# First unit's q split on GpSimd, wide maxima by one transfer, paired scores in units 4 and 7

## The edit

Unit 0's q is split by GpSimd and its k by VectorE, which first computes both rotations, k's in tiles of its own (slices of `hidden`); k's parts count on a semaphore of their own. For wide units `maxT` has its rows in the order (part, head, query tile), and one transfer goes from it into `q_aug`; attention units keep the way through device memory. In units 4 and 7, exp and max steps are put at even places, two at a time. The loads of pieces 1 to 3 of the first `q_aug` wait for piece 0 to land rather than for k's store. All tables of places are replaced by one for each unit, and HOLD and MAX_LATE have other values.

```diff
-VECTOR_SPLITS = {0}
+VECTOR_SPLITS = {(0, 1)}
+TOGETHER_UNITS = {4, 7}
...
-PREP_FIRST = {"norm_stats": [1], "norm_apply": [6], "x_transpose": [12], "qk_project": [13, 29],
-              "qk_split": [27, 33], "v_project": [28], "stack": [29, 35]}
+PREP_0 = {"norm_stats": [6], "norm_apply": [11], "x_transpose": [16], "qk_project": [25, 27], "qk_split": [25, 34],
+          "v_project": [31], "stack": [38, 43]}
...
-MAX_LATE = [39, 33, 23, 14, 16, 18, 22, 24, 25, 21, 15, 18, 14]
+MAX_LATE = [40, 33, 23, 18, 16, 17, 22, 24, 25, 21, 15, 15, 13]
...
-HOLD = {"x_transpose": 29, "qk_project": 37, "v_project": 32, "heads_transpose": 41, "out_project": 23,
-        "x1_transpose": 32, "logits": 29, "shared_out": 23, "expert": 33, "max_rows": 23, "heads_out": 27,
-        "mlp_up": 22, "max_scores": 25, "exp_scores": 19}
+HOLD = {"x_transpose": 29, "qk_project": 25, "v_project": 20, "heads_transpose": 32, "out_project": 17,
+        "x1_transpose": 26, "logits": 23, "shared_out": 29, "expert": 27, "max_rows": 17, "heads_out": 27,
+        "mlp_up": 28, "max_scores": 25, "exp_scores": 19}
...
-    if u and (is_ffn(u) != is_ffn(u - 1) or u in MAX_PAIRS):
+    if u and (is_ffn(u) != is_ffn(u - 1) or u - 1 in TOGETHER_UNITS or u in MAX_PAIRS):
         m += 1 - m % 2
-    return start + m * (end - start) // TILES
+    return together(start + m * (end - start) // TILES)
+
+
+def together(place):
+
+    return place - place % 2 if place // TILES in TOGETHER_UNITS else place
...
-            put(i, "exp_scores", i // TILES, i % TILES // 4, i % 4)
+            put(together(i), "exp_scores", i // TILES, i % TILES // 4, i % 4)
...
+        def rotated(u, qk):
+
+            if u == 0 and qk:
+                return hidden[:, 0, :], hidden[:, 1, :], hidden[:, 2, :]
+            return rope_c[:, :], rope_s[:, :], qf[:, :]
...
+        def rotate(eng, seq, own_wait, u, qk):
+
+            c, s, q = rotated(u, qk)
+            seq(eng.tensor_tensor(s, s, sinT[:, :], ALU.mult))
+            own_wait()
+            if u:
+
+                eng.wait_ge(part_done, parts_before(u, qk))
+            return eng.tensor_tensor(q, c, s, ALU.add)
...
                 if qk == 0:
-                    if u + i == 1 and i:
-                        k_stored(queue)
+                    if u == 0 and i == 1:
+                        queue.wait_ge(first_loaded[0], 16 * FIRST_DMAS)
...
+                    if is_ffn(u):
+                        p0 = product_rows(u)
+                        sp.dma_start(q_aug[p0:p0 + PARTS, r, at, :].rearrange("c h (t q) -> c (h t) q", q=128),
+                                     maxT[0:TT * PARTS * n, :].unsqueeze(1)).then_inc(max_loaded[i], 16)
+                        continue
                     sp.dma_start(rows_i.rearrange("(c t q) -> t c q", t=TT, q=128), maxT[0:TT * PARTS * n, :])\
                         .then_inc(maxT_stored, 16)
...
-                    split_rows = max_parts[:, 0:TT * PARTS * n].rearrange("p (t c h) -> p t c h", t=TT, c=PARTS)
+                    order = "p (c h t) -> p t c h" if ffn else "p (t c h) -> p t c h"
+                    split_rows = max_parts[:, 0:TT * PARTS * n].rearrange(order, t=TT, c=PARTS)
```

More of the change, by code:

```diff
@@ L172, in max_rows_before, with narrow_rows_before @@
     return sum(max_pieces(v) for v in range(u))
+def narrow_rows_before(u):
+    return sum(max_pieces(v) for v in range(u) if not is_ffn(v))
 def slot_dmas(u, i):
@@ L250 @@
-MAX_LATE = [39, 33, 23, 14, 16, 18, 22, 24, 25, 21, 15, 18, 14]
+PREP_0 = {"norm_stats": [6], "norm_apply": [11], "x_transpose": [16], "qk_project": [25, 27], "qk_split": [25, 34],
+          "v_project": [31], "stack": [38, 43]}
+PREP_1 = {"norm_stats": [22], "norm_apply": [26], "x_transpose": [50], "qk_project": [54, 64], "qk_split": [63, 73],
+          "v_project": [61], "stack": [65, 79]}
+PREP_2 = {"norm_stats": [13], "norm_apply": [16], "x_transpose": [20], "qk_project": [23, 35], "qk_split": [25, 63],
+          "v_project": [21], "stack": [56, 71]}
@@ new lines @@
+PREP_3 = {"norm_stats": [0], "norm_apply": [10], "x_transpose": [13], "qk_project": [30, 38], "qk_split": [34, 45],
+          "v_project": [19], "stack": [39, 57]}
+PREP_4 = {"norm_stats": [9], "norm_apply": [11], "x_transpose": [15], "qk_project": [17, 33], "qk_split": [29, 33],
+          "v_project": [17], "stack": [38, 48]}
+PREP_5 = {"norm_stats": [6], "norm_apply": [12], "x_transpose": [15], "qk_project": [17, 32], "qk_split": [21, 32],
+          "v_project": [19], "stack": [32, 32]}
+PREP_6 = {"norm_stats": [6], "norm_apply": [8], "x_transpose": [13], "qk_project": [23, 33], "qk_split": [27, 48],
+          "v_project": [14], "stack": [37, 49]}
@@ new lines @@
+PREP_7 = {"norm_stats": [8], "norm_apply": [12], "x_transpose": [15], "qk_project": [19, 36], "qk_split": [31, 51],
+          "v_project": [24], "stack": [44, 68]}
+PREP_8 = {"norm_stats": [-5], "norm_apply": [10], "x_transpose": [13], "qk_project": [24, 36], "qk_split": [34, 50],
+          "v_project": [31], "stack": [34, 51]}
+PREP_9 = {"norm_stats": [-2], "norm_apply": [13], "x_transpose": [18], "qk_project": [22, 34], "qk_split": [28, 59],
+          "v_project": [31], "stack": [35, 68]}
@@ new lines @@
+PREP_10 = {"norm_stats": [-3], "norm_apply": [9], "x_transpose": [12], "qk_project": [25, 36], "qk_split": [26, 36],
+           "v_project": [24], "stack": [40, 59]}
+PREP_11 = {"norm_stats": [9], "norm_apply": [11], "x_transpose": [14], "qk_project": [21, 36], "qk_split": [34, 52],
+           "v_project": [36], "stack": [61, 64]}
+POST_0 = {"heads_out": [4, 4], "heads_transpose": [8], "out_project": [10], "rms_stats": [12, 56],
+          "rms_apply1": [19], "x1_transpose": [21], "logits": [29], "mlp_up": [23, 26, 28, 34],
+          "router": [29, 31, 37, 38, 39, 39, 39, 41], "shared_out": [33], "expert": [39, 41, 42, 46, 47, 47, 50, 51],
+          "rms_apply2": [60], "ffn_out": [63]}
@@ new lines @@
+POST_1 = {"heads_out": [3, 4], "heads_transpose": [6], "out_project": [11], "rms_stats": [12, 60],
+          "rms_apply1": [16], "x1_transpose": [20], "logits": [23], "mlp_up": [22, 32, 32, 32],
+          "router": [24, 27, 29, 29, 36, 37, 37, 37], "shared_out": [35], "expert": [40, 40, 40, 42, 46, 48, 52, 54],
+          "rms_apply2": [64], "ffn_out": [64]}
+POST_2 = {"heads_out": [4, 4], "heads_transpose": [7], "out_project": [9], "rms_stats": [12, 57], "rms_apply1": [15],
+          "x1_transpose": [18], "logits": [23], "mlp_up": [26, 27, 30, 35],
+          "router": [28, 28, 32, 36, 36, 38, 39, 41], "shared_out": [40], "expert": [41, 42, 45, 45, 46, 50, 51, 52],
+          "rms_apply2": [59], "ffn_out": [63]}
@@ new lines @@
+POST_3 = {"heads_out": [3, 3], "heads_transpose": [6], "out_project": [7], "rms_stats": [12, 64], "rms_apply1": [15],
+          "x1_transpose": [19], "logits": [23], "mlp_up": [27, 29, 30, 34],
+          "router": [26, 28, 29, 43, 44, 44, 44, 46], "shared_out": [39], "expert": [44, 47, 47, 50, 51, 52, 54, 57],
+          "rms_apply2": [67], "ffn_out": [72]}
+POST_4 = {"heads_out": [4, 4], "heads_transpose": [7], "out_project": [15], "attn_out": [41]}
+POST_5 = {"heads_out": [4, 8], "heads_transpose": [11], "out_project": [20], "attn_out": [25]}
@@ new lines @@
+POST_6 = {"heads_out": [2, 2], "heads_transpose": [6], "out_project": [15], "attn_out": [25]}
+POST_7 = {"heads_out": [3, 3], "heads_transpose": [8], "out_project": [10], "attn_out": [25]}
+POST_8 = {"heads_out": [4, 6], "heads_transpose": [8], "out_project": [10], "rms_stats": [11, 68],
+          "rms_apply1": [15], "x1_transpose": [19], "logits": [25], "mlp_up": [22, 32, 37, 38],
+          "router": [35, 36, 40, 40, 42, 42, 44, 44], "shared_out": [42], "expert": [45, 47, 51, 53, 57, 59, 59, 64],
+          "rms_apply2": [73], "ffn_out": [89]}
@@ new lines @@
+POST_9 = {"heads_out": [3, 4], "heads_transpose": [8], "out_project": [10], "rms_stats": [12, 67],
+          "rms_apply1": [16], "x1_transpose": [19], "logits": [21], "mlp_up": [22, 26, 30, 33],
+          "router": [24, 34, 37, 37, 37, 39, 41, 43], "shared_out": [40], "expert": [44, 48, 49, 53, 58, 58, 59, 64],
+          "rms_apply2": [70], "ffn_out": [71]}
+POST_10 = {"heads_out": [3, 4], "heads_transpose": [7], "out_project": [8], "rms_stats": [9, 56], "rms_apply1": [14],
+           "x1_transpose": [16], "logits": [20], "mlp_up": [20, 23, 27, 32],
+           "router": [27, 29, 30, 31, 31, 32, 32, 35], "shared_out": [31],
+           "expert": [34, 35, 40, 41, 43, 47, 47, 51], "rms_apply2": [59], "ffn_out": [60]}
@@ new lines @@
+POST_11 = {"heads_out": [40], "heads_transpose": [41], "out_project": [43], "rms_stats": [46], "rms_apply1": [50],
+           "x1_transpose": [51], "logits": [55], "mlp_up": [55, 58, 59, 60],
+           "router": [55, 55, 58, 60, 64, 64, 66, 68], "shared_out": [64], "expert": [66, 69, 75, 83]}
+POST_12 = {"heads_out": [4], "heads_transpose": [6], "out_project": [7], "rms_stats": [7], "rms_apply1": [14],
```

(67 more changed lines are left out.)

## What the kernel has to compute

```python
# attention inside the FFN block: 16 heads of 8 channels, 512 x 512 scores per head
q = rope(src @ Wq); k = rope(src @ Wk_c @ Wk); v = src @ Wv_c @ Wv
sa = softmax(q @ k.T / sqrt(8)) @ v @ Wo
x1 = rmsnorm(src + sa, norm1_w)
shared = swiglu(x1 @ W_shared_in) @ W_shared_out
routed = sum_e (swiglu(x1 @ W1_shared) @ W2_experts[e]) * w[:, e]     # top 2 of 4 in one of 2 groups
ffn = rmsnorm(x1 + shared + routed, norm2_w)
# attention block: the left 64 channels, 16 heads of 4, softmax(q @ k.T / scale) @ v @ Wo + bo
x = x + 0.5 * ffn(layernorm(x)); x = x + attn(layernorm(x)); x = x + 0.5 * ffn(layernorm(x))
```

## Where the time went without the edit

| | before |
|---|---|
| profiled execution, its own time | 863.97 us |
| its span | 862.2 us |
| TensorE (PE) busy | 810.3 us, 94% |
| VectorE (DVE) busy | 672.4 us, 78% |
| ScalarE (ACT) busy | 498.6 us, 58% |
| GpSimd (POOL) busy | 349.9 us, 41% |
| longest single wait of TensorE | 14.8 us, for `k_aug`, until 30.09 us |
| 511 to 575 us (about unit 7): PE, DVE, ACT busy | 63.50, 58.30, 45.37 of 64 us |
| chain that ended last, by engine | PE 71%, DVE 14%, POOL 5%, ACT 4%, DMA 3% |

### Its profile

One profiled execution on the slowest core, in us unless ns is written; L12 is line 12 of the kernel. 1 busy time (PEld: TensorE's weight loads), 2 busy tenths in 40 slices (PEclk: granted clock), 3 DMA queues, 4 the chain that ended last, 5 costly groups with the idle time before them and its releaser, 6 DMA issues.

```text
span 862.2 us, 13324 instructions
## 1 busy us (share of the span) xinstructions
PE 810.3 (94%) x4362; PEld 305.2 (35%) x4362; DVE 672.4 (78%) x1311; ACT 498.6 (58%) x1063; POOL 349.9 (41%) x766
## 2 busy tenths in 40 slices
PE   3589999999999999999998999999999999999995
PEld 2122334434333333333322223233344344345453
DVE  5786998778759767876989998899986688683356
ACT  1045775456537636753787777767764475377441
POOL 2163425462543354254333434325143813443453
PEclk9587999999999999999999999999999999999999
DMA  3453311120100010001011130403102200000000
GB/s 109 139 148 90 88 61 47 31 73 3 47 32 1 22 58 3 2 21 59 3 40 40 45 109 22 128 8 94 60 15 62 76 15 2 2 14 3 1 13 13
DMA packets 25048, 38.81 MB, mean 45 GB/s; under 512 B 6596, under 2 KB 22212, under 8 KB 23372
## 3 DMA queue, kind: packets, MB, share of 16 engines
q1 hardware_dynamic: 23873, 36.25, 14.6%
q10 hardware_dynamic: 1107, 1.72, 0.6%
HBM read 28.01 MB, written 9.50 MB: 44 GB/s over the span
## 4 chain that ended last, share of the span: by engine, by line
PE 71%; DVE 14%; POOL 5%; ACT 4%; issue 4%; DMA 3%; ACTq 0%; POOLq 0%; DVEq 0%
PE ps_out L818 16%; PE ps L757 13%; PE ps L791 12%; PE ps L882 11%; DVE maxes L972 9%; PE ps L867 6%; PE ps L737 2%; ACT probs L1153 2%; PE ps_out L807 2%; PE ps L779 2%; PE ps L874 2%; PE ps L744 1%; PE ps L845 1%; DVE src L1052 1%; DMA max_parts_rows<-maxT 1%
## 5 line engine op out<-in xcount | busy, mean ns | idle before, releaser
L1153 ACT ACTIVATE probs<-ps 128x512 f32<-128x512 f32 x768 | 416.8, 596 | 256.1 <-PE ps L791 233.0
L972 DVE TENSOR_REDUCE maxes<-ps 128x1 f32<-128x512 f32 x768 | 481.1, 681 | 67.8 <-PE ps L757 66.1
L757 PE MATMUL ps<-k_aug,q_aug 72*128 72x512 bf16 (+1 forms) x768 | 259.0, 392 | 17.7 <-DMA k_aug<-qk_parts 14.8
L791 PE MATMUL ps<-q_aug,k_aug 75*128 75x512 bf16 (+1 forms) x704 | 243.6, 385 | 6.1 <-DMA q_aug<-max_parts_rows 3.1
L818 PE MATMUL ps_out<-probs,v_aug 128*18 128x512 f32 x1408 | 187.1, 604 | 4.4 <-ACT probs L1153 3.1
L757 PEld LDWEIGHTS ps<-k_aug,q_aug 72*128 72x128 bf16 (+1 forms) x768 | 66.0, 98 | 190.9 <-issue 140.7
L882 PE MATMUL ps<-w,hidden 128*128 128x512 f32 x256 | 118.4, 596 | 1.0 <-DVE hidden L1029 1.0
L791 PEld LDWEIGHTS ps<-q_aug,k_aug 75*128 75x128 bf16 (+1 forms) x704 | 61.5, 97 | 136.3 <-issue 78.9
L1065 DVE TENSOR_TENSOR prod<-ps,gate 128x512 f32<-128x512 f32 x56 | 38.7, 691 | 58.8 <-PE ps L882 51.3
L1257 POOL TENSOR_SCALAR max_parts<-maxes 128x16 bf16<-128x16 f32 (+1 forms) x38 | 10.3, 271 | 151.1 <-DVE maxes L972 151.1
L1347 POOL TENSOR_TENSOR prod<-prod 128x512 f32<-128x512 f32 x28 | 35.5, 1268 | 73.3 <-DVE prod L1065 43.5
(11 more groups left out here) (127 smaller groups left out, 739.3 us busy)
## 6 DMA issues: line engine op xcount, KB each, us to landing
q_aug<-qk_parts SPq DMA_DIRECT2D x7, 1152.0 KB
k_aug<-qk_parts SPq DMA_DIRECT2D x21, 384.0 KB
qk_parts<-parts SPq DMA_DIRECT2D x45, 128.0 KB, 2.3
q_aug<-qk_parts SPq DMA_DIRECT2D x12, 288.0 KB
k_aug<-qk_parts SPq DMA_DIRECT2D x24, 96.0 KB
qk_parts<-parts SPq DMA_DIRECT2D x24, 64.0 KB, 2.0
k_aug<-qk_parts ACTq DMA_DIRECT2D x12, 96.0 KB
X<-in_x_dram SPq DMA_DIRECT2D x4, 256.0 KB, 4.2
```

The source lines that it names most:

```text
L757: pe.matmul(bank(use[i]), q_aug[p0:p1, r, at, qt * 128:(qt + 1) * 128], k_aug[p0:p1, r, at, :], start=True, stop=True).then_inc(bank_full[ ...
L791: pe.matmul(bank(use[i]), k_aug[p0:p1, r, at, kt * 128:(kt + 1) * 128], q_aug[p0:p1, r, at, :], start=True, stop=True).then_inc(bank_full[ ...
L972: dve.tensor_reduce(maxes[:, u % 2, qt, at:at + 1], full(use[0]), AX.X, ALU.max).then_inc(bank_free[use[0][0]], 1)
L1153: act.activation(probs[:, step % P_RING, c:c + exp_run(u), :], both(use), ACT.Exp, scale=scale)\
```

## On the chip

New time over old: 0.9869, so faster.

| | before | after |
|---|---|---|
| median of 4 runs | 864.45 us | 853.45 us (851.95 to 854.42) |
| ratio | | 0.9869, 95% interval 0.9843 to 0.9894 |
| profiled execution, its own time | 863.97 us | 854.07 us |
| its span | 862.2 us | 851.9 us |
| PE, DVE, ACT, POOL busy | 810.3, 672.4, 498.6, 349.9 us | 803.8, 672.3, 499.1, 356.5 us |

The kernel became 11 us faster. Runs of one of these kernels can lie several microseconds apart, and the longer ones show a lower mean granted clock of TensorE (the kernel before, in 38 runs beside the experiments: 861.05 us at 0.979 to 873.41 us at 0.963); ranges are given where that matters.

A forecast was written before the change was run, and what follows sets the result against it. The first unit has nothing to hide behind; from the second on TensorE sets the pace. 2.4 + 1.6 + 1.7 + 2 + 2.5 = 10.2 us, of which 9 taken off 864.0: 855.0 us, range 847.5 to 862.0.

The forecast's parts named there:

- main line: Whole kernel: start-up 2.4, maxima 1.6 and 1.7, clock 2, unit 7 2.5 us; 9 us off 864.0 after losses.
- q's split off VectorE brings k forward by 2.4 us: Start-up, first unit: q's split moves to GpSimd, leaving VectorE's chain, so k's parts come 2.4 us sooner.
- a way to the other side: Start: VectorE and GpSimd slow each other, k gains nothing; with bank waits in twelve units, 868 us; chance of slower 0.09.
- One transfer of about 2 us saves 1.6 us on the first piece: First maxima: one transfer of about 2 us replaces store and reload of 1.92 + 1.67 us, saving 1.6 us.
- The second transfer takes 1.7 us off a stall of 2.87: Second maxima: the single transfer takes 1.7 us off TensorE's 2.87 us idle for the reload.
- The clock: 4.7 us, counted by half, as 2: After the second-maxima stall: if the clock no longer drops to 0.50, 4.7 us comes back; given one half, 2 us.
- Pairs free 5 us in unit 7, of which VectorE lets 2.5 through; unit 4 gains nothing: Unit 7: paired exps free 0.32 us a step, 5 us in 16; VectorE busy, so 2.5 counted; unit 4 overlaps already.
- unit 4 overlaps already: Unit 4: its products were taken to overlap already, so pairing there adds nothing to the sum.
- The moved places count as zero: Other moved places: counted as zero, because TensorE waits little there.
- 1.2 us off for VectorE and the moved order: Whole sum: some of the 10.2 us is lost on VectorE and the moved order, so 9 is taken.

## Review

### Why the prediction was right, and which of its steps were wrong

The forecast was 855.0 us, 9 us faster, against a measured 853.45 us, 11.0 us faster. Its main line held: the start and the attention units carry the gain, 9.4 and 3.9 us of it in the profiled runs, from which the end takes some back. That the sum came so near is partly luck, as the steps below were off in both directions.

The main cause of the measured outcome is the first unit: of the 10.2 us by which the profiled run of the kernel after is shorter, 9.4 are there when unit 1 begins. The mechanism that was shown to carry most of it is that the row maxima of wide units reach `q_aug` by one transfer: with only that put back through device memory the kernel took 861.0 us (857.8 to 864.0 in ten runs), 7.5 us more, and unit 1 began 8.0 us later. Only 1.7 us of these lie ahead of the first exponential; the other 6.3 passed in unit 0 at a granted clock of 0.50 (1.2 GHz) until 68.2 us, where the kernel after had full clock but for 3.4 us. Whether the way through memory causes that clock is not shown: it had fallen at 40.9 us, before the first store was issued, and the fastest of the ten runs, with a mean clock of 0.982 as in the kernel after's profiled run, still took 857.8 us, 4.3 more than the kernel after's median. Nor do the parts add up to the whole. The old places with all mechanisms also took 7.5 us more, and the new places without the pairs 15, so each is worth that much only beside the others.

How much of the 11 us the clock makes can be bounded by runs of equal mean clock. At 0.979 the kernel before took 861.05 to 861.28 us, and the three variants of the kernel after that hardly differ from it (q split on VectorE, the old gate of the loads, the old last two tables) 853.6 to 855.8 us. So an estimated 5 to 8 us of the gain are there without a difference in the mean clock, which does not say where in a run the clock was low.

Over the profiled runs, what unit 0 cost from its first exponential to unit 1's, beside TensorE's waits for the maxima and the low clock behind 50 us:

```
                                  unit 0    waits for maxima   clock 0.50 behind 50 us
before                            62.7 us   0.21, 2.87 us      63.7 to 73.9 us
wide maxima through memory        61.9      1.74, none         to 68.2
no pairs in units 4 and 7         59.2      none, 2.11         59.0 to 69.2
after                             55.6      1.44, 1.70         59.3 to 62.7
old places, new mechanisms        56.4      0.51, 0.19         none
q split on VectorE                55.4      none, 0.83         none
old gate of the loads             56.5      none, none         to 53.3
old last two tables               56.5      none, none         to 53.6
```

The three kernels that ran at the low clock for 10 us or more behind 50 us took 3.6 us or more longer than the kernel after; the others agree within 1.1 us, whatever clock they had before 50 us, where VectorE's maxima set the pace (6.00 us busy of 6 from 50 to 56 us after). The clock's effect is seen by comparing the traces; it wasn't varied by itself. The run without pairs has the kernel after's order of steps in unit 0, and its 3.6 us more there are a difference between two runs and not between two kernels.

**q's split off VectorE brings k forward by 2.4 us.** This step failed by the term of the split. The first max product came 2.9 us sooner (27.23 against 30.09), but with q's split alone back on VectorE it came at 28.84, so the split is worth 1.6 us there, and 0.7 us of the median, within the spread. What I left out of the sum is that VectorE works beside GpSimd: a product of two tiles took 1.24 us instead of 0.69, the sum behind it 0.98 instead of 0.69, a cast 1.19 instead of 0.43, and k's first part was ready 0.7 us sooner, not 2.4. I had named this as a way to the other side, and I had GpSimd's four operations at 3.6 us, which took 4.4. The Trainium skill's page SBUF — State Buffer, section "SBUF: two separate sides", says that VectorE and GpSimd share one pair of ports by an exclusive lock, held for a whole instruction, which binds VectorE when it has two inputs in SBUF or runs in a two-port mode. The trace agrees: each of the three slowed operations read SBUF and ended 0.3 to 0.6 us behind the GpSimd operation that was running when it began, and two that read PSUM beside GpSimd took 0.68 and 0.73 us, as before. The other 1.25 us of the 2.9 are a shorter last load of `k_aug` (3.71 us instead of 5.02 from the same moment of issue, with q's split on VectorE); what shortened it wasn't separated, and putting the old gate of the loads back alone, beside the new split, left the product at 27.18.

**One transfer of about 2 us saves 1.6 us on the first piece.** The size was about right: with the way through memory put back, the first exponential came 1.7 us later. The transfer took 2.9 us, though, and not 2; beside the same loads, store and load took 4.7 us, where they had taken 3.6 before. And in the kernel after the transfer was issued 1.6 us late, behind weights in the queue of the sync engine. The copy to `maxT` in ScalarE's timeline, and the sync engine's own:

```profile
39.56 0.27 ACT L1203 ACTIVATE maxT<-ps 48x128 bf16<-48x128 bf16 x1 [5.08 <-PE ps L816]
```

```profile
40.30 0.58 SPq L717 DMA_DIRECT2D w_in<-in_ffn_W_shared_in_dram  x1
40.92 0.43 SPq L717 DMA_DIRECT2D w_in<-in_ffn_W_shared_dram  x1
41.40 0.86 SPq L729 DMA_DIRECT2D q_aug<-maxT  x1
```

`maxT` was ready at 39.83 us. Before, the store went out at 42.65 us, when `maxT` was ready. So unit 0's exponentials began only 2.3 us sooner than before, where k's 2.9 and these 1.7 make 4.6. Bringing the transfer forward doesn't pay by itself: with only the old gate of the first loads put back it was issued 1.3 us sooner, at 40.12 us, and TensorE had no wait for it, but ran at half clock there, and the first exponential began 0.1 us sooner.

**The second transfer takes 1.7 us off a stall of 2.87.** It took off 1.2: 1.70 us are left. The transfer itself took 6.59 us beside the loads of unit 1; what fell away is the reload of 1.65 us.

**The clock: 4.7 us, counted by half, as 2.** This term was too small, and unit 0 is where the gain exceeded the forecast. The low stretch shrank from 10.2 to 3.4 us; these 6.8 us are by the same reckoning 3.4 us of work. Unit 0's exponentials took 7.1 us less in all; the stall explains 1.2 and the low stretch 3.4 of them, and 2.5 are not assigned. Counting by half was fair in kind, since the same order of unit 0's steps gave a low stretch of 3.4 us after a stall of 1.70 and one of 10.2 us after 2.11. The Trainium skill's page TensorE: Matmul & The Clock Gate, section "What's actually happening", says that the gate goes by how busy TensorE has been recently. The order of these stalls and low stretches agrees with it, but with the way through memory TensorE stayed at 0.50 from 50 to 68 us while it was busy 6.00 us of every 6.

**Pairs free 5 us in unit 7, of which VectorE lets 2.5 through; unit 4 gains nothing.** Unit 7 gained 1.7 us, less than the 2.5. The 64 us that I read for it reached 15 us into unit 8; in its own 51.8 us VectorE was busy 46.7. That unit 4 overlaps already was wrong: it gained 3.2 us. I had looked at one stretch of it where exp and max products of different halves ran side by side. What I left out is unit 5, which took 1.6 us longer, so that the four attention units gained 3.9 us together; with the old places and the same pairs they gained 0.1. With the pairs taken out of the new places units 7 and 4 took 4.5 and 16 us longer, an estimated 10 of the 16 by a clock that was at 0.50 for 20.5 us behind waits of 0.67 and 0.59 us.

**The moved places count as zero.** This step failed too. With the places of before and all mechanisms the median was 860.9 us, 7.5 above the kernel after. Half of these runs took 863.5 to 864.6 us at a mean clock of 0.969 and half 855.5 to 858.3 us at 0.979 to 0.981. By the median of that faster half, 856.6 us, the places are worth some 3 us with the clock up; the rest goes with how often it stays up. The lead at unit 11 was 15.4 us with the new places and 8.9 with the old. Behind it the new places gave back 5.2 us and the old 0.1: 3.3 us because TensorE had 524 products between unit 11's first and last exponential instead of 514, and 1.9 us behind the last one, in the profiled run alone. The two last tables make only 6 of these 10 products (853.7 us with their old places); the other 4 come with the other tables. In my sum I had taken 1.2 us off for VectorE and the moved order, where the moved order brought something.

### What to carry to other kernels

Look for a short stall of TensorE at the start of steady work and read the granted clock behind it: here a stall of 2.9 us was followed by 10 us at half clock. Take several runs with their mean clock before you put a difference down to one edit, as the same kernel can differ by more than the edit does. A lead read in the middle of a kernel may be work put off: count the products that are left. A free engine isn't a free offload if it works on the same memory as the one relieved; take the durations from a stretch where both work. A transfer on the critical path is late by whatever its queue issues ahead of it.

### What the runs showed of the hardware

- With the maxima through device memory the clock stayed at 0.50 for 27.3 us (40.9 to 68.2) though TensorE was busy 6.00 us of 6 in three windows on end; a continuously busy engine did not get the full clock back for 18 us.
- In the middle of the kernel, waits of 0.67 and 0.59 us, behind 5 us in which TensorE was busy 4.31, were followed by 20.5 us at half clock (unit 4 without pairs); in the kernel after a wait of 1.44 us was followed by none and one of 1.70 us by 3.4 us.
- One kernel's time went with the mean granted clock of its runs: the kernel before took 861.05 to 861.28 us at 0.979, 863.2 to 864.9 us at 0.976, 866.9 to 870.1 us at 0.969 and 873.4 us at 0.963.
- Beside GpSimd, VectorE's cast of one f32 tile in SBUF took 1.19 us instead of 0.43 and a product of two tiles 1.24 instead of 0.69, while GpSimd's last two operations took 0.95 and 1.48 us, against 0.61 and 1.16 us for its first cast and subtraction. GpSimd's first cast ran beside VectorE operations that read PSUM, and neither engine was slower there.
